# Routed experts in blocks of 128 tokens, tokens stationary, the next step's expert numbers loaded behind each first product

## The chip, the cores and the metric

One Trainium2 chip, one of its cores. The metric is the device time of one launch in microseconds (us). A time is the median of three runs; the profile is one further execution. A core has five engines that run their own instruction streams and wait for each other on semaphores: TensorE (PE; its weight loads are PEld), VectorE (DVE), ScalarE (ACT), GpSimd (POOL) and SyncE (SP), which issues most DMAs.
## The reference

Linear attention with a gate, a layer norm, then a mixture of 16 experts of which each token takes 4, a shared expert, and a second layer norm. 8 batches of 512 tokens, 256 features, float32.

```
x  = layernorm(x + (sigmoid(x Wg + bg) * attn(elu(q)+1, elu(k)+1, v)) Wo + bo)
s  = softmax(x gate_w^T)               # 16 scores in 4 groups; the 2 best groups, in them the 4 best experts
y  = sum over the 4 chosen experts e of s[e] * (silu(x w1[e]) * (x w3[e])) w2[e]
z  = (silu(x ws1) * (x ws3)) ws2       # shared expert, hidden width 256
out = layernorm(x + y + z)
```

An expert has a hidden width of 128: w1 and w3 are 256x128, w2 is 128x256.

## The kernel before

Attention runs batch by batch. Each product that must be exact is made of three float16/bfloat16 products (`product`: high x high, high x low, low x high). Each token's row is written four times into a DRAM region of its experts (`dispatch`, indirect DMAs on GpSimd), one buffer `expert_in` for each of two waves of 4 batches. VectorE's plan (`plan_pairs`) counts the tokens of each expert and cuts the regions into pairs: 256 rows of one expert. Since counts are not multiples of 256, a wave has a fixed number of 48 pairs (32 full ones' worth of tokens, 16 to spare), so 96 steps in all. Unfilled rows are zeroed by DMAs (`fill_spare`, `fill_end`).

A step handles one pair, and all engines run the 96 steps in one pipeline, called the expert stage here:

- SP (`load_xs`) reads the pair's first row from `pair_row` into a register and loads 256 rows into `xs` (four buffers in `kv`); `store_ys` stores the results to `expert_out`.
- PE, step g: `transpose_xs(g + 2)` (four 128x128 transposes into `t_bank`), then `chunk_of(g)`, which loads the expert's number from `pair_chunk` into a register, then `up_pair(g)`: 12 products of 256 columns with the expert's w1 and w3 stationary and the tokens moving, into one bank `h_even` or `h_odd`; then `down_pair(g - 2)`: 6 products of 256 columns with the hidden values stationary.
- ACT and DVE split the transposed tokens into high and low parts (`xst_hi`, `xst_lo`), make silu(h1) * h3 (`pair`, into `bias_heads`), split that too (`wa_hi`, `wa_lo`), and copy results out (`ys_copy`).
- POOL dispatches the second wave's rows during the first wave's steps and gathers the first wave's results (`gather`) during the second's, both paced by the count of products done (`h_ready`). DVE adds the gathered rows (`combine`) and writes the normed rows (`final_norm`).

The loops of PE hold eight steps (`two_groups`). A register does not outlive the loop's body, so the first two steps of a body load the number of the pair two steps back once more for `down_pair`: 10 loads in eight steps, 118 in all (the first body has 8).

After the last step comes a tail: the shared expert of four batches on PE, and the gathers of the second wave.

Of the kernel before, what the change touches and what calls it, by code (L numbers as in the profile page):

```python
# [11 lines left out]
I32 = mybir.dt.int32  # L12
# [5 lines left out]
PLAN_STEPS = 8  # L18
# [14 lines left out]
def attention_and_experts(nc: bass.Bass, x, Wq, bq, Wk, bk, Wv, bv, Wg, bg, Wo, bo,  # L33
# [13 lines left out]
    NPAIR = WT * TOP_K // 2 + E  # L47
    PAIR = 2 * P
    MOST = WB * S // PAIR
    REGION = (MOST + 1) * PAIR  # L50
    SPARE = NPAIR - WT * TOP_K // 2
    SLOTS = E * REGION + SPARE * PAIR
# [3 lines left out]
    PLAN_GROUPS = 7  # L56
    FILL_ROWS = 512
    FILLS = SPARE * PAIR // FILL_ROWS
    FILLED = 16 * (FILLS + E)
    assert (P, KC, TT, E, INTER, SHARED) == (128, 2, 4, 16, 128, 2) and NPAIR == RING * GROUPS_OF_PAIRS  # L60
    assert NB == 8 and WAVES == 2 and PAIRS == 9 and S == 512 and GROUPS_OF_PAIRS == 2 * WB + 4
    assert SPARE * PAIR == FILLS * FILL_ROWS and FILLS == 8
# [8 lines left out]
    with ExitStack() as ctx:  # L71
# [23 lines left out]
        end_zeros = wa_flat[:, 0:PAIR * D // P].rearrange("p (t d) -> p t d", d=D)  # L95
# [10 lines left out]
        gw_sb = sb("gw_sb", [E, D])  # L106
# [3 lines left out]
        k_exp = sb("k_exp", [P, TT, D])  # L110
        bk_hi = sb("bk_hi", [1, D], HI)
# [31 lines left out]
        plan_sb = sb("plan_sb", [P, P + E * E + MOST + NPAIR + E])  # L143
# [3 lines left out]
        pair_no = plan_sb[:, P + E * E + MOST:P + E * E + MOST + NPAIR]  # L147
        region_start = plan_sb[:, P + E * E + MOST + NPAIR:]
# [6 lines left out]
        n_pairs = sb("n_pairs", [P, E])  # L155
        pairs_end = sb("pairs_end", [P, E])
        region_left = sb("region_left", [P, E])
        first_pair = sb("first_pair", [P, E])
# [7 lines left out]
        pair_expert_f = sb("pair_expert_f", [1, NPAIR])  # L166
        pair_row_f = sb("pair_row_f", [1, NPAIR])
        pair_chunk = sb("pair_chunk", [1, WAVES * NPAIR, 1], I32)
        pair_row = sb("pair_row", [1, WAVES * NPAIR, 1], I32)
# [22 lines left out]
        s_pair = kv_heads[:, :, :].rearrange(flat)  # L192
        a_pair = bias_heads[:, :, :].rearrange(flat)
# [6 lines left out]
        last_count_bank = h_banks[0][1]  # L200

# [36 lines left out]
        at_hi_ready, at_lo_ready = sem("at_hi_ready"), sem("at_lo_ready")  # L238
# [21 lines left out]
        def _(sp):  # L260
# [26 lines left out]
            def rows_of(dram, row):  # L287
                return dram[bass.ds(row, PAIR), :].rearrange("(p t) d -> p t d", p=P)
# [5 lines left out]
            def fill_end(w, i):  # L294

                row = sp.value_load(fill_row[0:1, i, :], min_val=0, max_val=SLOTS - PAIR)
                sp.dma_start(rows_of(xs_dram[w], row), end_zeros).then_inc(zero_filled[w], 16)
# [17 lines left out]
            for b in range(2, 5):  # L315
                next_stage(2 * b - 1)
                for i in range(4 * (b - 2), 4 * (b - 1)):
# [1143 lines left out]
```

## Time and profile before

| | |
|---|---|
| median of three runs | 702.73 us (698.27 to 711.99) |
| the profiled execution: own time, span | 701.33 us, 699.6 us |
| busy: PE, PEld | 523.5 us (75%), 358.0 us (51%) |
| busy: DVE, ACT, POOL | 426.7 us (61%), 300.5 us (43%), 289.4 us (41%) |
| granted clock of TensorE, mean of the span | 0.913 of 2.4 GHz |
| DMA | 118.63 MB, mean 170 GB/s |

A row of the timeline gives the start, the duration, the engine, the source line, the operation with its output and input tiles, and in brackets the idle time before it with what ended it; "issue" is idle time in which the engine waited for nothing that the profile shows. Matmuls are pipelined: what counts is the distance from one start to the next, not the printed duration.

### The profile page before, as it was taken

The page shows a single profiled execution, that of the slowest core. Times are in us where ns is not written, and L with a number is a line of the kernel's source. Part 1 is how long each engine was busy: PE and PEld are TensorE (multiplying, and loading weights), DVE is VectorE, ACT ScalarE, POOL GpSimd, SP SyncE. Part 2 cuts the span into 40 slices and gives each one's busy share as a digit, 9 for nine tenths or more (in the row PEclk, how much of TensorE's full clock was granted, in tenths as well). Part 3 has the DMA queues.
Part 4 walks back from the last instruction along what each step waited for, and adds up shares of the span by engine and source line. Part 5 has one row for each costly group of instructions (what it writes and reads, how often), then busy time and mean ns, then how long its engine had stood idle before and what let it go on. Part 6 is the DMA issues. An engine that isn't in the chain of part 4 may idle for free.

```text
span 699.6 us, 13483 instructions
## 1 busy us (share of the span) xinstructions
PE 523.5 (75%) x3554; PEld 358.0 (51%) x3555; DVE 426.7 (61%) x1200; ACT 300.5 (43%) x659; POOL 289.4 (41%) x334
## 2 busy tenths in 40 slices
PE   1899887779987877978887787788888779773200
PEld 1355544446454446766675566576676556432100
DVE  2447783767655777557764344376767657585384
ACT  2536654435344252546655455465555436121000
POOL 1000126364455330645553300544446350777664
PEclk9999998798998989999999999999999998996555
DMA  7022338284552212677777776577777763333332
GB/s 192 25 76 77 136 105 286 82 282 134 229 214 76 90 54 60 209 227 236 236 246 254 241 249 207 172 236 225 248 248 233 234 195 136 98 113 123 88 112 98
DMA packets 64091, 118.63 MB, mean 170 GB/s; under 512 B 9760, under 2 KB 23088, under 8 KB 64048
## 3 DMA queue, kind: packets, MB, share of 16 engines
q1 hardware_dynamic: 51216, 84.55, 36.9%
q0 software_dynamic: 12288, 33.57, 15.4%
q8 instruction: 19, 0.31, 0.2%
q14 instruction: 24, 0.20, 0.1%
q10 hardware_dynamic: 544, 0.00, 0.0%
HBM read 55.17 MB, written 62.91 MB: 169 GB/s over the span
## 4 chain that ended last, share of the span: by engine, by line
PE 35%; DVE 18%; issue 17%; POOL 8%; SPq 8%; ACT 6%; DMA 4%; another core or an unknown queue 4%; ACTq 0%; DVEq 0%; POOLq 0%
PE h_even L1149 4%; PE t L1340 4%; PE h_even L1151 3%; PE h_even L1150 3%; PE h_odd L1149 3%; PE h_odd L1151 3%; PE h_odd L1150 3%; PE y L1186 2%; POOL wa_stage L452 2%; SPq L327 2%; POOL q_fm L452 2%; POOL gate L452 2%; DMA kv<-expert_in 1%; DVE x_all L1055 1%
## 5 line engine op out<-in xcount | busy, mean ns | idle before, releaser
L440 POOL DMA_INDIRECT expert_in<-x_all,slots x128 | 131.3, 1026 | 112.8 <-PE h_odd L1151 45.0
L452 POOL DMA_INDIRECT wa_stage<-expert_out,result_of x64 | 62.8, 981 | 28.1 <-issue 17.9
L1340 PE MATMUL t<-ident,kv 128*128 128x128 f32 x384 | 60.3, 281 | 16.2 <-DMA kv<-expert_in 11.4
L452 POOL DMA_INDIRECT q_fm<-expert_out,result_of x32 | 32.4, 1012 | 89.5 <-DMA expert_out<-q_exp 64.6
L1044 DVE TENSOR_TENSOR wa_lo<-bias_heads,wa_hi 128x256 bf16<-128x256 f32 x96 | 40.4, 421 | 47.2 <-ACT wa_hi L642 35.4
L426 POOL TENSOR_SCALAR neg_mean<-mv 128x4 f32<-128x4 f32 x16 | 4.7, 292 | 154.1 <-DVE mv L699 154.0
L1149 PE MATMUL h_even<-xsT_hi,we_hi 128*128 128x256 f16 x192 | 55.1, 287 | 10.8 <-issue 10.1
L1340 PEld LDWEIGHTS t<-ident,kv 128*128 128x128 f32 x384 | 45.4, 145 | 23.2 <-issue 11.5
L1151 PE MATMUL h_even<-xsT_hi,we_lo 128*128 128x256 f16 x192 | 54.8, 285 | 1.7 <-issue 1.7
L1150 PE MATMUL h_even<-xsT_lo,we_hi 128*128 128x256 bf16 x192 | 54.8, 285 | 1.3 <-issue 1.3
L1025 DVE TENSOR_TENSOR xsT_lo<-t,xsT_hi 128x512 bf16<-128x512 f32 x72 | 49.5, 688 | 9.9 <-ACT xsT_hi L617 6.8
L617 ACT ACTIVATE xsT_hi<-t 128x512 f16<-128x512 f32 x72 | 42.1, 586 | 14.7 <-PE t L1340 11.2
L642 ACT ACTIVATE wa_hi<-bias_heads 128x256 f16<-128x256 f32 x96 | 39.7, 414 | 19.4 <-DVE bias_heads L1036 14.1
L1186 PE MATMUL y<-wo_sb,gated 128*128 128x256 f32 x128 | 34.4, 429 | 13.5 <-DVE gated L686 13.5
L1036 DVE TENSOR_TENSOR bias_heads<-h_even,kv_heads 128x256 f32<-128x256 f32 x48 | 20.1, 419 | 33.8 <-ACT kv_heads L634 31.7
L1036 DVE TENSOR_TENSOR bias_heads<-h_odd,kv_heads 128x256 f32<-128x256 f32 x48 | 20.1, 420 | 32.6 <-ACT kv_heads L634 29.5
L452 POOL DMA_INDIRECT gate<-expert_out,result_of x32 | 31.6, 989 | 17.8 <-PE h_even L1151 8.9
L529 ACT ACTIVATE kv<-h_even 128x256 f32<-128x256 f32 x32 | 12.4, 386 | 61.5 <-PE h_even L1151 54.6
L1186 PEld LDWEIGHTS y<-wo_sb,gated 128*128 128x128 f32 x128 | 27.5, 218 | 20.6 <-DVE gated L686 15.8
L624 ACT ACTIVATE k_exp<-y 128x512 f32<-128x512 f32 x48 | 28.7, 598 | 20.4 <-PE y L1373 11.5
L634 ACT ACTIVATE kv_heads<-h_odd 128x256 f32<-128x256 f32 x48 | 18.3, 382 | 42.6 <-remote 21.4
L624 ACT ACTIVATE q_exp<-y 128x512 f32<-128x512 f32 x48 | 28.7, 598 | 17.6 <-PE y L1373 12.5
(222 smaller groups left out, 1523.0 us busy)
## 6 DMA issues: line engine op xcount, KB each, us to landing
kv<-expert_in SPq DMA_DIRECT2D x96, 256.0 KB
expert_out<-k_exp SPq DMA_DIRECT2D x48, 256.0 KB
expert_out<-q_exp SPq DMA_DIRECT2D x48, 256.0 KB
expert_in<-wa_stage SPq DMA_DIRECT2D x16, 512.0 KB
expert_in<-wa_stage SPq DMA_DIRECT2D x32, 256.0 KB
stage<-in_L_ffn_w SPq DMA_DIRECT2D x48, 128.0 KB
x_in<-in_L_attn_x SPq DMA_DIRECT2D x8, 512.0 KB
out<-gated SPq DMA_DIRECT2D x8, 512.0 KB
```

What stands on the lines that cost most here:

```text
L440: pool.indirect_dma_start(xs_dram[b // WB], bass.IndirectOffsetOnAxis(ap=slots[:, b, t, j:j + 1], axis=0), x_all[:, b, t, :], None).then_i ...
L452: pool.indirect_dma_start(y_got[i][:, j, :], None, ys_dram[w], bass.IndirectOffsetOnAxis(ap=result_of[:, b, t, j:j + 1], axis=0)).then_inc ...
L617: act.activation(xsT_hi[r][:, :, :], t_bank[r % 2][:, :].rearrange("p (c n) -> p c n", c=KC), ACT.Copy).then_inc(xst_hi_ready, 1)
L624: act.activation(ys[r][:, :, :], y_bank[r % 2][:, :].rearrange("p (t d) -> p t d", t=2), ACT.Copy).then_inc(ys_copied, 1)
L1025: dve.tensor_tensor(xsT_lo[r][:, :, :], t_bank[r % 2][:, :].rearrange("p (c n) -> p c n", c=KC), xsT_hi[r][:, :, :], ALU.subtract).then_in ...
L1036: dve.tensor_tensor(a_pair, h_banks[r % 2][0][:, 2 * P:], s_pair, ALU.mult).then_inc(pair_a_ready, 1)
L1044: dve.tensor_tensor(aT_lo[r % 2][:, :], a_pair, aT_hi[r % 2][:, :], ALU.subtract).then_inc(at_lo_ready, 1)
L1149: pe.matmul(dst, sta_hi, mov_hi, start=start, stop=False)
L1150: pe.matmul(dst, sta_hi, mov_lo, start=False, stop=False)
L1151: return pe.matmul(dst, sta_lo, mov_hi, start=False, stop=stop)
L1186: last = pe.matmul(y_bank[h][:, (t % 2) * D:(t % 2 + 1) * D], gated[:, c, t * P:(t + 1) * P], wo_sb[:, c, :], start=c == 0, stop=c == KC - 1)
L1340: last = pe.transpose(t_bank[r % 2][:, c * 2 * P + i * P:c * 2 * P + (i + 1) * P], xs[r][:, i, c * P:(c + 1) * P], ident[:, :])
```

## The change

Blocks of 128 rows replace pairs of 256. A wave has 80 blocks (64 full ones' worth, 16 to spare); a step takes two of them, block p and block p + 40, which in general belong to two experts. A wave has 40 steps, the whole 80. Since one step has two experts, the tokens become the stationary operand and the expert's w1 and w3, side by side, the moving one: again 12 products of 256 columns in each step. The hidden values then come out with tokens on the partitions, so that two more transposes (`turn_a`, into the second bank of the pair) turn them before they are split; splitting moves one step later on ACT (`at_hi`) and DVE (`at_lo`). `transpose_xs` writes its columns at a stride of two, which sorts the two blocks.

Each step needs two expert numbers (`chunks_of`) and two row numbers (`load_xs`). TensorE loads the two numbers of step g + 1 behind `up_pair(g)`; in the first two steps of a body it also loads those of step g - 2 again, and a body's first step loads its own two at the body's start: 20 loads in eight steps, 196 in all (the first body has 16).

Besides: the plan runs over 80 blocks with 16 experts and has nine steps in place of eight; `fill_spare` writes 8 times 512 rows in place of 16; the results' rows are numbered anew (`place_results` has five parts); dispatches and gathers are paced to 40 steps; the norm of the first three batches' rows moves from DVE to ACT (`final_norm`), between the steps of the second wave, with a wait on GpSimd (`out_ready`) that keeps it from overwriting the scales.

```diff
             def load_xs(w, p, r, first=False):
-                row = sp.value_load(pair_row[0:1, NPAIR * w + p, :], min_val=0, max_val=SLOTS - PAIR)
+                rows = [sp.value_load(tile_row[0:1, h, NPAIR * w + p, :], min_val=0, max_val=SLOTS - P) for h in range(2)]
                 if not first:
                     sp.wait_ge(xs_transposed, NPAIR * w + p - RING + 1)
-                sp.dma_start(xs[r][:, :, :], rows_of(xs_dram[w], row)).then_inc(xs_loaded[r], 16)
+                for h in range(2):
+                    sp.dma_start(xs[r][h * P // 2:(h + 1) * P // 2, :, :],
+                                 rows_of(xs_dram[w], rows[h])).then_inc(xs_loaded[r], 16)
...
                         gather(TT * b + t)
-                        if b > 0 and t == (1 if w == 0 else TT - 1):
+                        if b > 0 and t == (2 if w == 0 else TT - 1):
+                            if 1 < b <= EARLY + 1:
+                                pool.wait_ge(out_ready, b - 1)
                             rstd_of(NB + b - 1)
...
-                act.activation(s_pair, h_banks[r % 2][0][:, 0:2 * P], ACT.Silu).then_inc(pair_silu_ready, 1)
+                act.activation(s_pair[:, :, :], h_pair[r % 2][:, :, 0, :], ACT.Silu).then_inc(pair_silu_ready, 1)
+                if late(g, 1):
+                    at_hi(g - 1, (r - 1) % RING)
                 if r >= 2:
                     ys_copy(g - 2, r - 2, group)
                 elif late(group, 1):
                     ys_copy(g - 2, r + 2, group - 1)
-                act.wait_ge(pair_a_ready, g + 1)
-                if late(g, 2):
-                    act.wait_ge(ys_ready, g - 1)
-                act.activation(aT_hi[r % 2][:, :], a_pair, ACT.Copy).then_inc(at_hi_ready, 1)
...
+            for p in range(NPAIR):
+                pair(NPAIR + p, p % RING, GROUPS_OF_PAIRS + p // RING, p < NPAIR - 2)
+                b, t = (p - NORM_PAIR) // 9, (p - NORM_PAIR) % 9
+                if 0 <= b < EARLY and t < TT:
+                    final_norm(b, t)
...
-            def chunk_of(g):
-                return pe.value_load(pair_chunk[0:1, g, :], min_val=SHARED, max_val=NCH - 1)
-
-            def up_pair(g, r, chunk):
+            def chunks_of(g):
+                return [pe.value_load(tile_chunk[0:1, h, g, :], min_val=SHARED, max_val=NCH - 1) for h in range(2)]
+
+            def up_pair(g, r, chunks):
                 if late(g, 2):
                     pe.wait_ge(pair_a_ready, g - 1)
-                for k in range(2):
+                for h, chunk in enumerate(chunks):
+                    tok = slice(h * P, (h + 1) * P)
                     for c in range(KC):
-                        cols = slice((c * 2 + k) * INTER, (c * 2 + k + 1) * INTER)
-                        last = product(h_banks[r % 2][0][:, k * PAIR:(k + 1) * PAIR],
-                                       we_hi[:, chunk, cols], we_lo[:, chunk, cols],
-                                       xsT_hi[r][:, c, :], xsT_lo[r][:, c, :], c == 0, c == KC - 1)
+                        cols = slice(c * 2 * INTER, (c + 1) * 2 * INTER)
+                        last = product(h_banks[r % 2][0][:, h * 2 * INTER:(h + 1) * 2 * INTER],
+                                       xsT_hi[r][:, c, tok], xsT_lo[r][:, c, tok],
+                                       we_hi[:, chunk, cols], we_lo[:, chunk, cols], c == 0, c == KC - 1)
                 last.then_inc(h_ready, 1)
+            def turn_a(g, r):
+                pe.wait_ge(pair_a_ready, g + 1)
+                if late(g, 2):
+                    pe.wait_ge(at_lo_ready, g - 1)
+                for h in range(2):
+                    last = pe.transpose(turned_a[r % 2][:, h * P:(h + 1) * P], a_pair[:, h, :], ident[:, :])
+                last.then_inc(a_turned, 1)
...
-                chunks = []
+                chunks = [chunks_of(RING * q)]
                 for i in range(2 * RING):
                     g, r = RING * q + i, i % RING
                     pe.wait_ge(xst_lo_ready, g + 1)
                     if not (last and i >= 2 * RING - 2):
                         transpose_xs(g + 2, (r + 2) % RING, q + 1 + (i + 2) // RING)
-                    chunks.append(chunk_of(g))
                     up_pair(g, r, chunks[i])
+                    if i < 2 * RING - 1:
+                        chunks.append(chunks_of(g + 1))
+                    if i >= 1 or late(q, 1):
+                        turn_a(g - 1, (r - 1) % RING)
                     if i >= 2:
                         down_pair(g - 2, (r - 2) % RING, chunks[i - 2])
                     elif late(q, 1):
-                        down_pair(g - 2, (r - 2) % RING, chunk_of(g - 2))
+                        down_pair(g - 2, (r - 2) % RING, chunks_of(g - 2))
```

What stands in a row on TensorE in the second step of a body, from the x transposes to the start of `down_pair`. A load of one number is an ISA row (its address), a TENSOR_LOAD and two ISA rows (the number taken, its bounds). Before:

```order
L1340 MATMUL t<-ident,kv 128x128 x4
L1345 ISA
L1345 TENSOR_LOAD pair_chunk
L1345 ISA x2
L1149 ISA
L1149 MATMUL h_odd<-xsT_hi,we_hi 128x256
...
L1151 MATMUL h_odd<-xsT_hi,we_lo 128x256
L1345 ISA
L1345 TENSOR_LOAD pair_chunk
L1345 ISA x2
L1367 ISA
L1367 MATMUL y<-we_hi,wa_hi 128x256
```

and now (the second pair of loads stands in a body's first two steps alone):

```order
L1366 MATMUL t<-ident,kv 128x128 x4
L1174 ISA
L1174 MATMUL h_odd<-we_hi,xsT_hi 128x256
...
L1176 MATMUL h_odd<-we_hi,xsT_lo 128x256
L1370 ISA
L1370 TENSOR_LOAD tile_chunk
L1370 ISA x3
L1370 TENSOR_LOAD tile_chunk
L1370 ISA x2
L1393 MATMUL h_even<-ident,bias_heads 128x128 x2
L1370 ISA
L1370 TENSOR_LOAD tile_chunk
```

No load stands between the transposes and the up products any more; two, and in two of eight steps four, stand between the up products and the down products, and the two transposes of `turn_a` are new.

SP, one step's load. Before:

```order
L327 TENSOR_LOAD pair_row
L327 ISA x2
L329 REGISTER_ALU
L330 ISA
L330 DMA kv<-expert_in 128x512
```

and now:

```order
L331 TENSOR_LOAD tile_row
L331 ISA x2
L331 TENSOR_LOAD tile_row
L331 ISA x2
L335 ISA
L335 DMA kv<-expert_in 64x512
L335 ISA
L335 DMA kv<-expert_in 64x512
```

One load of a number and one DMA became two of each; the bytes of a step are the same.

## Rows read from the trace of the kernel before

**Rows 1.** Stages (before, during, after the 96 steps): us, busy of each engine, PEclk, DMA
```profile
0.00:274.30 274.30, 218.89 (x1214) 126.44 (x1215) 173.33 (x562) 121.51 (x258) 89.15 (x114) 0.93 0.40 133
274.30:585.30 311.00, 257.33 (x2079) 205.14 (x2080) 185.11 (x464) 164.89 (x377) 127.55 (x136) 0.96 0.70 223
585.30:699.60 114.30, 47.24 (x263) 26.44 (x261) 68.26 (x176) 14.07 (x26) 72.72 (x84) 0.73 0.35 111
```

**Rows 2.** Timeline of TensorE, first and last up products of the stage
```profile
274.33 0.39 PE L1149 MATMUL h_even<-xsT_hi,we_hi 128*128 128x256 f16 x1 [0.26 <-issue]
...
274.73 0.42 PE L1151 MATMUL h_even<-xsT_hi,we_lo 128*128 128x256 f16 x1
274.94 0.42 PE L1149 MATMUL h_even<-xsT_hi,we_hi 128*128 128x256 f16 x1
...
585.67 0.27 PE L1367 MATMUL y<-we_hi,wa_hi 128*128 x1
```

**Rows 3.** Timeline of TensorE, a step with one load: up, down, next up
```profile
307.33 0.28 PE L1149 MATMUL h_odd<-wa_hi,we_hi 128*128 128x256 f16 x1
...
308.65 0.27 PE L1367 MATMUL y<-we_hi,wa_hi 128*128 x1
...
309.74 0.27 PE L1149 MATMUL h_even<-xsT_hi,we_hi 128*128 128x256 f16 x1
```

**Rows 4.** The same for a step with two loads, a body's second
```profile
325.57 0.28 PE L1149 MATMUL h_odd<-xsT_hi,we_hi 128*128 128x256 f16 x1
...
326.78 0.27 PE L1151 MATMUL h_odd<-xsT_hi,we_lo 128*128 128x256 f16 x1
327.48 0.28 PE L1367 MATMUL y<-we_hi,wa_hi 128*128 x1 [0.42 <-issue]
...
328.68 0.28 PE L1149 MATMUL h_even<-xsT_hi,we_hi 128*128 128x256 f16 x1
```

**Rows 5.** TensorE's register instructions by line: count, ns min/median/max, first and last start
```profile
L1345 PEldq FUSED_REGOPS  x218: 4/151/165, 273.9 to 583.3; - x109
L1345 PEldq TENSOR_LOAD <-pair_chunk x118: 16/308/997, 273.4 to 583.0; - x118
...
L1149 PEldq FUSED_REGOPS  x384: 3/46/692, 274.2 to 584.3; - x192
```

**Rows 6.** What TensorE waited for in the expert stage: us, times, longest
```profile
PE t L1340 <- DMA kv<-expert_in: 11.4, 9, 3.8
PE h_even L1149 <- issue: 10.1, 25, 0.9
PE y L1367 <- issue: 9.0, 18, 1.2
PE h_odd L1149 <- issue: 7.5, 17, 0.8
```

**Rows 7.** Timeline of SP's queue where `fill_end` runs beside the steps
```profile
400.55 0.36 SPq L330 DMA_DIRECT2D kv<-expert_in  x1
401.77 0.33 SPq L297 DMA_DIRECT2D expert_in<-wa_stage  x1
402.28 0.33 SPq L334 DMA_DIRECT2D expert_out<-q_exp  x1
403.71 0.36 SPq L330 DMA_DIRECT2D kv<-expert_in  x1
```

**Rows 8.** Timeline of VectorE, two operations of the first wave's plan
```profile
234.27 0.29 DVE L828 TENSOR_TENSOR stage<-total,plan_sb 128x128 f32<-128x128 f32 x1
...
235.91 0.94 DVE L844 TENSOR_TENSOR stage<-plan_sb,pairs_end 1x768 f32<-1x768 f32 x1
```

**Rows 9.** The chain that ended last, a piece in the attention stage
```profile
144.94 5.68 DMA stage<-in_L_ffn_w
```

**Rows 10.** Two stretches of the expert stage, columns as in rows 1
```profile
369.40:372.70 3.30, 1.23 (x10) 0.69 (x7) 3.20 (x7) 2.73 (x7) 2.50 (x3) 1.00 0.70 238
372.80:376.10 3.30, 2.92 (x14) 2.11 (x15) 0.69 (x1) 0.34 (x2) 1.25 (x2) 0.50 0.88 287
```

More of the change, by code:

```diff
@@ L316, in _ @@
                 next_stage(2 * b - 1)
-                for i in range(4 * (b - 2), 4 * (b - 1)):
+                for i in range(3 * (b - 2), min(3 * (b - 1), WAVES * FILLS)):
                     fill_spare(i)
@@ L360, in _ @@
             group(0, 0, first=True)
-            with sp.Fori(0, 3) as q2:
+            with sp.Fori(0, 2) as q2:
                 group(0, 2 * q2 + 1)
@@ L625, in ys_copy, with final_norm @@
                                ACT.Copy).then_inc(ys_copied, 1)
+            def final_norm(b, t):
+                if t == 0:
+                    act.wait_ge(rstd_ready, NB + b + 1)
+                    if b > 0:
+                        act.wait_ge(out_stored, 16 * b)
+                last = act.activation(o_sb[:, t, :], x_all[:, b, t, :], ACT.Identity, bias=shift[:, t:t + 1],
+                                      scale=rstd[:, t:t + 1])
+                if t == TT - 1:
+                    last.then_inc(out_ready, 1)
             def pair(g, r, group, ahead=True):
@@ L1026, in xst_lo, with pair @@
                                   xsT_hi[r][:, :, :], ALU.subtract).then_inc(xst_lo_ready, 1)
-            def pair(g, r, ahead=True, add=None, norm=None, whole=True, part=None):
+            def pair(g, r, ahead=True, add=(), part=None):
                 if ahead:
@@ L1073, in final_norm, with group @@
                     last.then_inc(out_ready, 1)
-            def group(q, b=None, tiles=(), norm=None, whole=True, parts=(), last=False):
+            def group(q, parts=()):
                 for r in range(RING):
-                    add = [(b, i // TOP_K, i % TOP_K) for i in tiles[r]] if tiles else None
-                    pair(RING * q + r, r, not (last and r >= 2), add, norm, whole,
-                         parts[r] if r < len(parts) else None)
-            q1 = GROUPS_OF_PAIRS
+                    pair(RING * q + r, r, part=parts[r] if r < len(parts) else None)
             xst_lo(0, 0)
@@ L1429, in _plan_constants @@
 def _plan_constants(np, token_tiles, experts):
[L1432 removed]
+    tiles = token_tiles * TOP_K + experts
     before = np.triu(np.ones((P, P)), 1)
     up_to_e = np.tril(np.ones((experts, experts))).reshape(1, -1)
[L1435 to L1438 removed]
+    starts = P * np.arange(token_tiles).reshape(1, -1)
+    tile_no = np.arange(tiles).reshape(1, -1)
+    region_start = 1 + P * (token_tiles + 1) * np.arange(experts).reshape(1, -1)
+    rows = [np.broadcast_to(a, (P, a.shape[1])) for a in (before, up_to_e, starts, tile_no, region_start)]
     return np.concatenate(rows, axis=1).astype(np.float32)
```

209 lines of the change are left out of this document (104 added, 105 removed).

## The prediction

> **What bounds the kernel now.** I read the windows by stage first [rows 1]. The 96 steps fill 311.0 of 699.6 us, and in them PE is busy 83%, more than any other engine (DVE 185 us, ACT 165, POOL 128); the DMA share is 0.70. So the stage belongs to TensorE's stream, and the reader should ask what makes a step. It runs from the first up product at 274.33 to the first down product behind the last up at 585.67 [rows 2]: 311.3 us, 3.24 us a step.
>
> The timeline has two clean kinds of step. In a step with one load, starts are 0.109 us apart all through: 22 products and transposes, 2.41 us from one up to the next (307.33 to 309.74) [rows 3]. The load hides there, because matmuls handed over earlier are still running. In a step with two loads the distance is 3.11 us (325.57 to 328.68): behind the last up product at 326.78 the next start would be due at 326.89, and it comes at 327.48, "issue" [rows 4]. What stands between is one load of a number, on a quiet queue. Hence the reading on which all rests: **TensorE's sequencer hands over nothing while it loads a number**; a load costs the step 0.70 us (3.11 less 2.41) once no matmuls are left in the queue, and standing behind an up product does not hide it.
>
> Loads are not all alike: the TENSOR_LOAD itself has a median of 0.308 us but goes up to 0.997 [rows 5]; the mean of its 118 durations is 0.436, 0.128 above the median.
>
> By these terms the stage before is 96 x 2.41 = 231, plus 22 loads beyond one a step x 0.70 = 15, plus 118 x 0.128 = 15: 262 us. The other 50 are waits: for rows to arrive (11.4 us) and "issue" ahead of up and down products, where a load found the queue empty (10.1, 9.0, 7.5) [rows 6], the change of waves, and small ones.
>
> **The change part by part.** *Steps.* 80 in place of 96, each again with 18 products of 256 columns and four x transposes, plus two transposes of `turn_a`. Loads: two a step and 36 more, 196 in place of 118.
>
> *A step's price.* The nearest row is the step with two loads, 3.11 us [rows 4]. Added are the two transposes, 2 x 0.109 = 0.22, and one more set of address sums, since the down products have two experts: two register instructions at the 46 ns of [rows 5], 0.09. That is 3.42. The sum:
> - 80 x 3.42 = 274
> - 36 further loads x 0.70 = 25
> - the spread of the load times, 196 x 0.128 = 25
> - waits: of the 50 us before I keep 12. Rows will be early, since TensorE takes them more slowly; stalls of loads are in the terms above; the change of waves and stray "issue" stay. Bounds 0 and 50.
>
> 336 us, against 311.3: **+25 us**. The gain of 16 steps (16 x 3.24 = 52) is more than eaten by 78 more loads and by every step having the price of a two-load step.
>
> *Loads behind the up product.* Moved out from before the up products, they no longer meet the four transposes (0.44 us) that covered a part of the single load; they now meet the end of the up products. TensorE is never far ahead, as the loads use up whatever lead it had. The place therefore changes little; the count decides. Bounds: nothing exposed (rival 1), or 0.31 to 1.0 us of TENSOR_LOAD each [rows 5]; I take the mean, being that of all 118.
> The Trainium skill (DMA: Bandwidth & Descriptors, section "Latency and other measured facts") gives tensor_load a floor of about 600 ns. The median of 0.308 us here is under it, and the measurement decides; by the page's figure the third term would be 196 x 0.29 = 57, and the forecast some 32 us higher.
>
> *ACT and DVE.* Splitting the hidden values a step later gives the chain turn, `at_hi`, `at_lo`, down a whole step of some 4 us. ACT needs 165/96 = 1.7 us a step and DVE 1.9 [rows 1]; both stay under 3.42, also with `final_norm` on ACT (12 operations) and adding on DVE in 40 steps rather than 48. Costed at nothing; the cover is TensorE's longer step. Without it each would cost what exceeds a step.
>
> *New waits.* ACT waits in `final_norm` for GpSimd's scales and for the output's store; behind it on ACT stand the next step's `xst_hi` and silu, for which TensorE waits. The scales follow the last added row by four steps, some 16 us, and the stores run two steps ahead; nothing, and if the cover fails three stalls of a few us, in the 50. GpSimd's `out_ready` wait stands ahead of gathers that are paced two steps apart: nothing.
>
> *SP.* A step now has two loads and three DMAs. The row for this exists: where `fill_end` runs beside the steps, SP also issues two loads and three DMAs, and needs 3.16 us from one to the next (400.55 to 403.71) [rows 7]. That is under 4.0, so SP follows. In the 16 steps with `fill_end` it has a third load and fourth DMA, 1.2 us (400.55 to 401.77): 4.4 us, 0.3 a step over TensorE's, 5 us; they are in the 12.
>
> *Ahead of the stage.* The plan's four operations over pairs grow from 768 to 1280 elements: 0.94 us each [rows 8] becomes 1.57, +2.5, and the count (0.29) doubles its elements: +2.8 in all, on VectorE, which TensorE awaits there. Half of the spare fills go; the one piece of the chain that is a stage load of DMA is 5.68 us [rows 9], but those loads are issued ahead of the fills: -1, between 0 and -6.
>
> *The tail* (114.3 us [rows 1]) keeps its gathers and shared expert: 0.
>
> Sum: 25 + 2.8 - 1 = +26.4, so 701.33 becomes 727.7; the profiled execution lies 1.4 under the median, and I forecast the median at **728 us**.
>
> **The rivals.** *1. The loads are hidden.* If the sequencer passes products on while a number is on its way, TensorE needs 24 x 0.109 = 2.62 us a step, and SP with 3.16 becomes the bound: 80 x 3.2 + 16 x 1.2 = 275 us, -36. It would come out at 667 to 670 us. It speaks for this that one-load steps show no gap at all [rows 3]; against it that the load in [rows 4], in just the place where all will stand, leaves 0.59 us empty. It decides if that gap vanishes.
> The Trainium skill (Advanced Engine Details and Errata, section "Sequencer Loop") says that other engine instructions can be read and queued while the sequencer's own code carries out a control instruction. By that rule this rival would win; the gap of 0.59 us in [rows 4] speaks against it here.
>
> *2. Loads stay quick.* With TensorE slower, fewer DMAs run at a time; if all loads take the median, the third term falls away, and if the waits go too, the forecast loses 25 + 12: 691 to 703 us, no difference to see. The wide spread in [rows 5] in a stage that is never without DMA speaks against it.
>
> *3. The clock falls.* In a body's first two steps four loads follow each other with next to no matmuls for some 2.5 us. In [rows 10] TensorE ran 10 matmul rows in 3.3 us and the granted clock then was 0.5, that is 1.2 GHz, in the next 3.3. There starts are 0.21 us apart (274.73 to 274.94) [rows 2], so that 24 of them need 5.1 us, 1.1 over the forecast's step of 4.05 or so. A few such steps hide in the time that TensorE idles anyhow; were half of the 80 steps like that, it would cost 40 x 1.1 = 44: 771 us.
>
> **How the numbers follow.** The forecast 0.70; rival 1 0.09; rival 2 0.13; rival 3 0.08. The forecast's own bounds come from the spread (loads at 0.35 rather than 0.436: -17; at 0.5: +13), the waits (-12, +38, hardly all) and the fills (-5): 702 to 752. That leaves out rival 1, most of 2 and most of 3, 2 in 10 with the forecast's own tails; so the range is 702 to 752. Within 2% of 702.73 (688.7 to 716.8, about what a measurement of this kernel can tell from no change) lie rival 2 and the low tenth of the forecast: 0.22. Faster: rival 1 and a rest, 0.10. Slower: 0.68.
>
> **What would show it.** In the profile of the changed kernel: a distance of about 3.4 to 4 us between up products in a body's later steps and about 5 in its first two, "issue" ahead of the transposes of `turn_a` as the largest idle time of PE, 196 TENSOR_LOADs on TensorE with a mean near 0.43 us, few waits for DMA, and a stage of about 336 us. The prediction is wrong if the up products come under 3.3 us apart, if the largest idle time of PE ends with DMA or with ACT's scales, or if the tail or the stretch ahead moves by more than 5 us.

## The result and the profile after

The changed kernel takes 760.35 us (median of ten runs, 753.3 to 765.06) against 701.5 us for the kernel before (ten runs, 697.44 to 711.99): a ratio of 1.083, 95% interval 1.078 to 1.088. It is slower, as forecast, but by 59 us where 26 were forecast, and outside the range of 702 to 752. The profiled execution took 751.66 us with a span of 749.9 us. Some executions of a kernel run 1.5% or more above its fastest, and the ratios leave them out; the profiled ones of e7 and e18 below and two of the four of e9 are of that kind.

The windows by stage of the changed kernel, with the columns of [rows 1], say where:

```profile
0.00:276.80 276.80, 217.83 (x1215) 125.59 (x1217) 176.69 (x571) 121.53 (x257) 91.37 (x114) 0.94 0.35 109
276.80:635.20 358.40, 254.47 (x1893) 199.46 (x1892) 160.40 (x401) 145.71 (x326) 126.28 (x136) 0.91 0.53 165
635.20:749.90 114.70, 49.25 (x259) 27.02 (x256) 66.86 (x171) 13.76 (x26) 72.64 (x84) 0.72 0.35 110
```

By the measure of [rows 2] the stretch ahead and the tail grew by 2.5 and 1.1 us. All else is the expert stage: it runs from 276.79 to 634.86, 358.1 us, against 311.3 before and 336 forecast. In it PE is busy 71%, less than before (83%): the engine that was to set the pace waits more.

TensorE's timeline in a quiet step, one of those that answer to [rows 4] (up, last up product, transposes of `turn_a`, down, next up):

```profile
354.76 0.27 PE L1174 MATMUL h_odd<-we_hi,wa_hi 128*128 x1
...
355.96 0.27 PE L1176 MATMUL h_odd<-we_hi,wa_lo 128*128 x1
356.88 0.41 PE L1393 MATMUL h_even<-ident,bias_heads 128*128 128x128 f32 x2 [0.65 <-issue]
357.12 0.27 PE L1174 MATMUL y<-we_hi,wa_hi 128*128 x1
...
358.22 0.27 PE L1174 MATMUL h_even<-we_hi,xsT_hi 128*128 x1
```

This is as forecast: 3.46 us a step, with the gap behind the last up product. But it is a quiet step: the 53 steps behind the first two of a body (the first body left out) have a median of 3.9 us and a mean of 4.4. And three of them take 2.62 to 2.78 us, next to the 24 x 0.109 = 2.62 of a step without any gap: there both loads hid. The loads of numbers, beside [rows 5], and what TensorE waited for from 274 to 632 us, beside [rows 6]:

```profile
L1370 PEldq TENSOR_LOAD <-tile_chunk x196: 3/306/989, 274.2 to 631.4; - x196
```

```profile
PE t L1366 <- DMA kv<-expert_in: 21.2, 11, 3.5
PE h_odd L1393 <- issue: 19.5, 24, 1.7
PE y L1174 <- issue: 12.9, 14, 1.5
PE h_even L1393 <- issue: 11.9, 16, 1.6
PE y L1174 <- DVE wa_lo L1082: 11.6, 10, 1.7
PE h_even L1393 <- DVE bias_heads L1070: 8.1, 2, 7.0
```

"Issue" ahead of `turn_a` (19.5 + 11.9) is the largest, as forecast, though it stands in 40 of 80 steps only. But the wait for rows grew from 11.4 to 21.2 us, where few were forecast, and so did two waits for DVE: over the whole stage those for `wa_lo` come to 17.6 us and those for `bias_heads` to 9.9, where the kernel before has 0.6 and 1.8. SP's queue where it also fills, which answers to [rows 7]:

```profile
433.64 1.18 SPq L335 DMA_DIRECT2D kv<-expert_in  x2
435.66 0.54 SPq L303 DMA_DIRECT2D expert_in<-wa_stage  x1
436.38 0.45 SPq L340 DMA_DIRECT2D expert_out<-q_exp  x1
438.68 1.16 SPq L335 DMA_DIRECT2D kv<-expert_in  x2
```

A turn is 5.04 us (433.64 to 438.68), not 4.4; and a DMA of 64 partitions occupies the queue for 0.54 us, where one of 128 took 0.33 [rows 7]. What SP waited for in the stage (276 to 635 us):

```profile
SPq L340 <- ACT q_exp L638: 19.9, 6, 10.6
SPq L340 <- ACT k_exp L638: 9.4, 8, 3.1
SPq L377 <- DMA expert_in<-wa_stage: 0.9, 1, 0.9
```

SP waits 30.2 us of 358.1; the rest, 328 us, is its own turns: 4.10 us a step. (Counted from load to load, less the waits, a turn takes 4.12 us on average without a fill and 5.53 with one; behind the last load SP only stores.) The forecast's step of TensorE is 336/80 = 4.20. So there are two streams of nearly the same length, and the question for the runs is which of them holds the stage.

### The profile page after: what moved, and what is told of

It reads as the page before. It is cut to its first block, busy times and chain, and to the rows that moved or that the text cites. A ratio compares the mean times of both kernels' runs of the same rounds, so it can differ in the third digit from the quotient of the medians.

```text
span 749.9 us, 13371 instructions
## 1 busy us (share of the span) xinstructions
PE 521.6 (70%) x3362; PEld 352.1 (47%) x3363; DVE 403.9 (54%) x1142; ACT 281.0 (37%) x607; POOL 290.3 (39%) x334
## 4 chain that ended last, share of the span: by engine, by line
PE 32%; issue 19%; DVE 14%; SPq 12%; POOL 6%; another core or an unknown queue 6%; ACT 5%; DMA 4%; ACTq 0%; DVEq 0%; POOLq 0%
SPq L331 4%; SPq L335 4%; PE t L1366 3%; PE h_even L1174 3%; PE h_even L1176 3%; PE h_even L1175 3%; PE h_odd L1174 2%; PE h_odd L1175 2%; PE h_odd L1176 2%; PE y L1211 2%; DVE x_all L1091 2%; POOL q_fm L458 2%; PE y L1174 2%; PE h_even L1220 2%
## 5 line engine op out<-in xcount | busy, mean ns | idle before, releaser
L1174 PE MATMUL y<-we_hi,wa_hi 128*128 (+1 forms) x192 | 54.9, 286 | 38.0 <-issue 13.8
L1366 PE MATMUL t<-ident,kv 128*128 128x128 f32 x320 | 54.9, 299 | 32.3 <-DMA kv<-expert_in 21.2
L1059 DVE TENSOR_TENSOR xsT_lo<-t,xsT_hi 128x512 bf16<-128x512 f32 x60 | 41.3, 690 | 59.8 <-ACT xsT_hi L625 44.0
L1176 PE MATMUL y<-we_hi,wa_lo 128*128 (+1 forms) x192 | 54.7, 285 | 0.0
L1175 PE MATMUL y<-we_lo,wa_hi 128*128 (+1 forms) x192 | 54.6, 285 | 0.0
L625 ACT ACTIVATE xsT_hi<-t 128x512 f16<-128x512 f32 x60 | 35.9, 600 | 37.2 <-PE t L1366 35.4
L1174 PE MATMUL h_even<-we_hi,xsT_hi 128*128 x160 | 49.4, 309 | 0.3 <-issue 0.3
L1175 PE MATMUL h_even<-we_lo,xsT_hi 128*128 x160 | 49.3, 308 | 0.0
L1176 PE MATMUL h_even<-we_hi,xsT_lo 128*128 x160 | 49.0, 306 | 0.0
L1174 PEld LDWEIGHTS y<-we_hi,wa_hi 128*128 128x128 f16 x192 | 19.3, 101 | 50.4 <-issue 45.8
L658 ACT ACTIVATE kv_heads<-h_even 128x256 f32<-128x256 f32 x40 | 15.5, 387 | 71.7 <-remote 43.0
```

Source lines behind the costliest of these rows:

```text
L625: act.activation(xsT_hi[r][:, :, :], t_bank[r % 2][:, :].rearrange("p (c n) -> p c n", c=KC), ACT.Copy).then_inc(xst_hi_ready, 1)
L1059: dve.tensor_tensor(xsT_lo[r][:, :, :], t_bank[r % 2][:, :].rearrange("p (c n) -> p c n", c=KC), xsT_hi[r][:, :, :], ALU.subtract).then_in ...
L1174: pe.matmul(dst, sta_hi, mov_hi, start=start, stop=False)
L1175: pe.matmul(dst, sta_hi, mov_lo, start=False, stop=False)
L1176: return pe.matmul(dst, sta_lo, mov_hi, start=False, stop=stop)
L1366: last = pe.transpose(turned[:, :, i], xs[r][:, i, c * P:(c + 1) * P], ident[:, :])
```

## Experiments

Ratios are to the kernel before, run on the same chip beside each kernel (it took 703 to 709 us there). Stages are measured as above, in the profiled execution. What lies ahead of the stage takes 271 to 286 us (e13: 331), so the stage says more than the total.

| run | what it is | us | ratio, 95% | stage, us |
|---|---|---|---|---|
| after | the change | 760.35 | 1.083, 1.078 to 1.088 | 358.1 |
| e1 | TensorE: one load for two numbers | 748.04 | 1.064, 1.052 to 1.076 | 349.6 |
| e2 | TensorE: loads without checks | 747.66 | 1.066, 1.056 to 1.075 | 353.1 |
| e3 | SP: one load for two numbers | 753.34 | 1.078, 1.066 to 1.091 | 361.3 |
| e4 | TensorE: one load in a body | 756.17 | 1.082, 1.071 to 1.092 | 353.0 |
| e5 | SP: one load in four steps | 739.79 | 1.048, 1.037 to 1.059 | 344.8 |
| e6 | e4 and e5 | 691.59 | 0.982, 0.973 to 0.991 | 292.2 |
| e7 | e6, stores issued by ACT | 705.98 | 0.993, 0.988 to 0.998 | not compared |
| e8 | before, both light | 703.35 | 0.993, 0.988 to 0.997 | 310.4 |
| e9 | e5, TensorE's loads spread | 706.65 | no interval (707.16 beside it) | 305.6 |
| e10 | e5, two unchecked loads behind up | 703.33 | 0.996, 0.992 to 1.000 | 306.6 |
| e11 | loads ahead of the up products | 766.11 | 1.082, 1.077 to 1.087 | 369.4 |
| e12 | before without checks | 694.57 | 0.984, 0.979 to 0.989 | 301.7 |
| e13 | e4, dispatches early | 804.47 | 1.140, 1.133 to 1.146 | 352.3 |
| e14 | e6, TensorE written out | 683.79 | 0.965, 0.960 to 0.970 | 287.0 |
| e15 | SP's half undone, another DMA form; the second block's results left out | 907.19 | 1.281, 1.269 to 1.292 | 506.5 |
| e16 | before and SP's half | 791.0 | 1.117, 1.113 to 1.121 | 399.0 |
| e17 | before and 96 more loads on TensorE | 731.25 | 1.032, 1.027 to 1.038 | 337.4 |
| e18 | before in the form of e14 | 680.57 | 0.959, 0.953 to 0.966 | not compared |

**One bound at a time: e1 to e4.** Each makes loads of numbers cheaper on one engine. `numbers`, here and below, loads several numbers into registers with one TENSOR_LOAD.

```diff
 # e1 and e3 (there with tile_row on SP): the two numbers side by side, one load
-tile_chunk = sb("tile_chunk", [1, 2, WAVES * NPAIR, 1], I32)
+tile_chunk = sb("tile_chunk", [1, WAVES * NPAIR, 2], I32)
-return [pe.value_load(tile_chunk[0:1, h, g, :], min_val=SHARED, max_val=NCH - 1) for h in range(2)]
+return numbers(mybir.EngineType.PE, tile_chunk[0:1, bass.ds(g, 1), :], SHARED, NCH - 1)
 # e2: as in the change, without the two register instructions that check bounds
+return [nc.values_load(tile_chunk[0:1, h, g, :], ..., skip_runtime_bounds_check_because=...) for h in range(2)]
 # e4: at a body's start, 20 numbers with one unchecked load
+chunks = chunks_of(RING * q - older, 2 * RING + older)
```

> The two expert numbers of a step stand side by side in tile_chunk, and TensorE reads both with one load (98 loads in place of 196); each number keeps its own bounds check. Theory T (the forecast's: TensorE's loads make the step, SP follows): from one load's start to the next the trace of the changed kernel has 0.66 us, of which some 0.2 stay for the second number's check, so 98 x 0.45 = 44 us go: 751.7 becomes about 708. Theory S (SP's queue is the second bound: its turn has 3.45 us without a wait, 5.05 with a fill, against TensorE's quiet step of 3.3 to 3.5): only the body's first two steps and the steps of the second wave gain, about half: 725 to 735, and TensorE's waits for DMA grow above 33 us.

> TensorE still loads 196 numbers, but without the two register instructions behind each that check its bounds. Theory T with a load's price in the load itself: 196 x 0.17 (the printed length of the check) = 33 us at most, 720; with the price in the whole sequence (0.66 us from start to start, 0.31 of it the load): 196 x 0.3 = 59 us, 693. Theory S: TensorE's step falls below SP's turn, and the gain stops at about 725.

> SP reads the two row numbers of a step with one load; TensorE is left as it is. Theory T: nothing outside the 16 steps with fills, where SP's turn falls from 5.05 to about 4.6: 744 to 750. Theory S: SP's turn falls from 3.45 to about 3.0 and from 5.05 to 4.6, TensorE's waits for rows fall from 33 us (the sum of its gaps ahead of the x transposes) to about 12, and the time to 725 to 732.

> TensorE loads all numbers of a body's eight steps (20, with those of the two steps before) with one load at the body's start and without bounds checks: 10 loads in all. Theory T: a step has 24 starts x 0.109 = 2.6 us and register sums of 0.1 to 0.2, so 80 x 2.8 plus 20 us of waits gives a stage of 245 in place of 358 us: about 640. Theory S: SP's turns set the pace, 64 x 3.45 + 16 x 5.05 = 302 us and the change of waves of some 8: about 700 to 705, with DMA ahead of the x transposes as the largest wait of TensorE.

Measured: 748, 748, 753 and 756 us. Theory T's numbers for the three edits of TensorE (708, 693 to 720, 640) are far off; theory S's were met by none of the four either. e1 and e2 come out 2% under the change, with 9 and 5 us off the stage. The most telling is e4: of 196 loads 10 are left, and the time is that of the changed kernel. Its stage is 353.0 us, 5 less than the change's, and began 9 us later; what PE and SP waited for in it:

```profile
PE t L1366 <- DMA kv<-expert_in: 78.5, 49, 4.5
```

```profile
SPq L340 <- ACT q_exp L638: 8.6, 4, 5.2
SPq L340 <- ACT k_exp L638: 3.9, 2, 3.2
SPq L377 <- DMA expert_in<-wa_stage: 1.0, 1, 1.0
```

TensorE now waits for rows, and SP waits for almost nobody, 13.5 us in 353: (353.0 - 13.5)/80 = 4.24 us a step are SP's own. So SP by itself makes a stage of 353 us. In e3 one load of two numbers was no cheaper than two: its median on SP is 0.70 us, where a single one has 0.28 in the changed kernel; the stage, 361.3 us, did not fall.

**SP light, then both: e5 to e8.** SP reads eight row numbers with one unchecked load; e8 does the like on both engines of the kernel before.

```diff
-rows = [sp.value_load(tile_row[0:1, h, NPAIR * w + p, :], ...) for h in range(2)]
+got = numbers(mybir.EngineType.SP, tile_row[0:1, bass.ds(NPAIR * w + RING * q, RING), :], 0, SLOTS - P)
 # e7, in ACT's pair(g): the store of step g - 3, SP's taken out
+act.wait_ge(ys_copied, NPAIR * w + p + 1)
+act.dma_start(ys_dram[w]...[p], ys[r][:, :, :]).then_inc(ys_stored[r], 16)
```

> SP reads the eight row numbers of four steps (and the four of their fills) with one load each and without bounds checks; the DMAs stay, TensorE keeps its 196 loads. SP's turn should fall from 3.45 to about 2.2 us (two DMAs with their sums 1.3, the store 0.6, a quarter of a load 0.25), with its stalls to 2.8. Theory S2 (SP and TensorE's loads are two bounds of nearly the same height, 4.45 us a step by the run without TensorE's loads, 4.2 by the forecast's sum): with SP out of the way the forecast's sum for TensorE's loads comes out, a stage of 330 to 340 us and 725 to 735. Theory C (the longer chain turn, at_hi, at_lo, down, or the waits of ACT and DVE, hold both): no change, 748 to 756.

> The edits of the run with one load in a body on TensorE and of the one with one load in four steps on SP together. Theory S2: both bounds fall, TensorE to 2.6 to 2.8 us a step, SP to 2.8; 80 x 2.9 and 25 us of waits are a stage of 257 in place of 358: 645 to 665, below the kernel before. Theory C: above 735.

> As the run with both light, and the results' stores are issued by ACT, one step after the copy, in place of SP. If SP is still the bound there (its turn loses 0.6 us): 20 to 40 us less than that run. If TensorE is: the same within 5 us. If ACT's turns become late, since a store waits for the copy: slower than that run by up to 80 x 0.3 = 24 us.

> The kernel before with the same two edits: one load without checks in a body on TensorE (10 or 8 numbers, 12 loads in place of 118), one in four steps on SP. Theory S2: its 50 us of waits and 30 us of further loads and their spread shrink to about 20; 96 x 2.45 plus 20 are 255 in place of 311: 645 to 655. If the two forms then stand level, what the change lost is the number loads alone. Theory C has no say here.

e5: with SP out of the way (it waits 100 us of its 345) the stage is 344.8 us, beside a forecast of 336 for TensorE's stream alone; the time was 740 where 725 to 735 were expected. So TensorE's sum stood within 9 us. e6: both together take 0.10 off the ratio (1.083 to 0.982), where e4 alone took 0.001 and e5 alone 0.035. Theory C fell. The 645 to 665 of S2 was missed too: the quiet step is 2.62 us as expected, but at the starts of bodies TensorE stands empty for up to 2.8 us, 15.6 in all ("issue" ahead of the x transposes), and it waits 20 us for `bias_heads` of DVE. SP, which waits 74 us of the 292, is no bound in e6; taking its stores away (e7) gained nothing, and the time rose by 1 to 2%, with intervals that overlap. e8 gained under 1%, far from the 50 us expected: its single load in a body is dear (below).

**Where the load stands: e9 to e11, and the checks alone: e12.**

```diff
 # e9 (inside up_pair, one load after each half), e10: both behind the up product; e9 and e10 unchecked and with e5's SP
+    if h == 0:
+        got = [chunk_of(g + 1, 0)] if fetch else None
 # e11, the change with checked loads of its own step
+chunks.append(chunks_of(g))
 up_pair(g, r, chunks[i])
-if i < 2 * RING - 1:
-    chunks.append(chunks_of(g + 1))
 # e12, the kernel before: both value_load's without bounds checks
```

> SP light as before (one load in four steps). TensorE has 196 unchecked loads again, one after the first six up products and one after the last six, each for the next step. In the run with one load in a body, each body's start stands empty for some 3 us (branch, a load of 1.6 us, the restart), 9 times. If a load of 0.31 us hides behind products handed over earlier, the step is 2.62 us and the body's start gets short: 691 less 15 to 25, 665 to 678. If each load shows some 0.3 us wherever it stands: 80 x 0.5 = 40 us more, less the body's start: 705 to 715.

> As the run with spread loads, but both unchecked loads behind the last up product, where the change has them. In the run without checks the gap ahead of the transposes of turn_a was 0.33 us a step on average: 80 x 0.3 = 24 us over the spread form; 690 to 705. If the place does not count, the same as spread within 5 us.

> The changed kernel with checked loads of the step's own two numbers ahead of its up products, as the kernel before has its one. Theory S2: SP's turn of 4.45 us still stands, so the time stays within 755 to 768 whatever TensorE's order is. If the place counts: the loads ahead meet the four transposes (0.44 us) and nothing else, two numbers of 0.66 us make the step 3.5 to 3.7, and the time changes by 80 x 0.2 = 16 us to either side.

> The kernel before with its single loads as they are, on TensorE and SP, but without the bounds checks. By the forecast's terms the 22 further loads of TensorE (15 us) shrink to half and the waits of 10 to 9 us ahead of up and down products with them: 15 to 20 us less, 685 to 695. If number loads cost the kernel before next to nothing, as the run of it with one load in a body suggests: within 5 us of before.

The place counts for little. Spread and behind have stages of 305.6 and 306.6 us, so spreading hid nothing there; these two executions took 703.34 and 701.39 us. Ahead (e11) has a ratio of 1.082, beside 1.083 for the change; but its stage is 11 us longer, with 81 us of "issue" ahead of up and down products, so ahead is no better and may be a little worse.

The checks do count. e10 is e5 without TensorE's checks, and its stage is 306.6 us in place of 344.8: 38 us for 196 checks, 0.195 us each. That is more than the loads themselves cost there, as e6, with 186 loads fewer, is only 14 us shorter still. The same edit on the change (e2), where SP's turns stand beside it, took 5 us off the stage. e12 takes 12.6 us off the kernel before (707.16 to 694.57).

**Each half of the change alone, on the kernel before: e16 and e17.**

```diff
 # e16: SP reads the row number twice and loads the pair in two DMAs of 64 partitions
-sp.dma_start(xs[r][:, :, :], rows_of(xs_dram[w], row)).then_inc(xs_loaded[r], 16)
+for h in range(2):
+    sp.dma_start(xs[r][h * P // 2:(h + 1) * P // 2, :, :],
+                 xs_dram[w][bass.ds(rows[h] + h * P, P), :].rearrange("(p t) d -> p t d", t=2)
+                 ).then_inc(xs_loaded[r], 16)
 # e17: one more load of the number behind each up product
 up_pair(g, r, chunks[i])
+chunk_of(g)
```

> The kernel before with SP's half of the change alone: two loads of the row number (the same number twice) and two DMAs of 64 partitions in each step, the same bytes. Theory T: SP's turn of 3.16 to 3.45 us stands against 3.24 us a step, so 0 to 20 us: 700 to 722. Theory S2: SP's turn with its stalls is 4.3 us, 5.05 and more with a fill: 80 x 4.3 + 16 x 5.3 + 10 = 440 in place of 311 at the most; with fewer stalls, 3.45 and 5.05, 367: 755 to 830.

> The kernel before with one more load of the step's number on TensorE, behind the up product, in each of the 96 steps (214 loads in place of 118). The forecast's price of 0.70 us a load: 67 us more, 770. If the loads fall into waits that are there anyhow (50 us of the 311): 30 to 40 us more, 735 to 742. If a load behind the up product hides: no change.

SP's half alone costs 83 us (708.14 to 791.0), and the stage grew by 88; the forecast had priced it at nothing. In its stage SP waits 15.2 us of 399, (399.0 - 15.2)/96 = 4.00 us a step its own (in the kernel before it waits 70.7 of 311, and its own are 2.5), and SP's queue has the largest share of the chain on the page; TensorE waits for rows:

```profile
SPq 30%; issue 20%; PE 17%; DVE 16%; DMA 5%; ACT 4%; POOL 4%; another core or an unknown queue 4%; ACTq 0%; DVEq 0%; POOLq 0%
```

```profile
PE t L1343 <- DMA kv<-expert_in: 74.6, 60, 3.5
```

96 more loads on TensorE cost 23 us (708.14 to 731.25), 0.24 us each and not 0.70. The gap ahead of the down products stands in the trace:

```profile
PE y L1367 <- issue: 41.2, 74, 1.9
```

But it stands in 74 of 96 steps and has 0.56 us each, 32 us more than before [rows 6]; and the stage grew by 26, so that 6 came out of other waits.

**Why SP's turn is 4.1 us: e13.** SP's instructions without a stall take 3.5 us, 5.04 with a fill. In the trace of e4 SP stands still for some 0.7 us (0.60 to 0.85, in an instruction other than a load or a DMA, or between two) 84 times in the stage, 74 times in that of the change. 62 of the 84 touch an indirect DMA of GpSimd; as these are about 1 us long and fill 34% of the stage, that alone proves little. e13, on e4, lets the second wave's dispatches go ahead of the steps:

```diff
-                if i > 0:
-                    pool.wait_ge(h_ready, 2 * i)
                 dispatch(rows[first + TOP_K * i:first + TOP_K * (i + 1)])
```

> On the run with one load in a body on TensorE (SP's turns make the step there, 4.45 us on average though its instructions take 3.45): GpSimd's dispatch of the second wave no longer waits for the steps, so its 64 indirect DMAs follow each other in the first 70 us of the stage. Theory G (an indirect DMA on GpSimd holds SP's queue up by some 0.7 us now and then): SP's turns outside the first 70 us and ahead of the gathers fall to 3.45, with a fill to 5.05, and rise in the first 70 us; the total stays within 10 us. Rival H (the 0.7 us come from SP's own loads and DMAs): they stay spread as they were.

Theory G holds where it could be tested. SP's queue in e13, first in a stretch without GpSimd (from 356 to 498 us GpSimd is busy 0.00 us), then among its gathers:

```profile
399.93 1.15 SPq L335 DMA_DIRECT2D kv<-expert_in  x2
...
403.42 1.16 SPq L335 DMA_DIRECT2D kv<-expert_in  x2
...
406.94 1.16 SPq L335 DMA_DIRECT2D kv<-expert_in  x2
...
410.45 1.16 SPq L335 DMA_DIRECT2D kv<-expert_in  x2
...
577.77 1.16 SPq L335 DMA_DIRECT2D kv<-expert_in  x2
...
601.83 1.16 SPq L335 DMA_DIRECT2D kv<-expert_in  x2
```

3.49 to 3.52 us a turn in the first; from 577.77 to 601.83 there are six turns, 4.01 on average. In the whole stretch without GpSimd SP never stands still in this way, where e4 has 29 such pauses in the same 32 turns; these turns take 3.77 us on average without a fill and 5.13 with one, in e4 4.32 and 5.60. That is 16 us gained, and lost again: the two turns up to 357.93 us, next to the last dispatches, take 26 us where e4 needs 13, and the second wave takes 3 us more. So the stage kept its length, 352.3 us. The expected total was missed (804, not 756), as the stage began 45 us later than in e4 (see the last section).

The kernel before has 79 such pauses in its stage. The turn of [rows 7], there 3.16 us, takes 5.11 a little earlier, beside 3.4 us of indirect DMAs:

```profile
388.57 0.36 SPq L330 DMA_DIRECT2D kv<-expert_in  x1
...
393.68 0.00 SPq L330 DMA_DIRECT2D kv<-expert_in  x1
```

**The best forms: e14 and e18, and a run that says little: e15.**

```diff
 # e14, on e6 (e18 the same for the kernel before): no loop on TensorE, 16 numbers behind an up product
-with pe.Fori(1, GROUPS_OF_PAIRS // 2) as q2:
-    two_groups(2 * q2)
+for q2 in range(all_groups // 2):
+    two_groups(2 * q2, last=q2 == all_groups // 2 - 1)
 # e15: one load, one DMA of the first block's rows to both halves of xs; the second block's results are left out
+sp.dma_start(xs[r][:, :, :], rows_of(xs_dram[w], row).unsqueeze(0).to_broadcast([2, P // 2, 2, D])
+             ).then_inc(xs_loaded[r], 16)
```

> As the run with both light, but TensorE's steps are written out rather than looped, so that registers live on: one unchecked load of 16 numbers in eight steps, behind the up product of the step before, none again for the two older steps, no branch. Theory S2: the empty time at 9 body starts, some 3 us each, shrinks to about 1 us: 665 to 680, against 691.6 with loops. If the starts of bodies are not what holds that run: 686 to 697.

> The kernel before in the form of the best run: TensorE's steps written out, one unchecked load of eight numbers in eight steps behind an up product, SP with one load in four steps. 96 x 2.41 = 231 us and 35 to 45 of waits are a stage of 266 to 276 in place of 311: 660 to 672, under the 684 of the changed kernel in that form. If the change of form to blocks of 128 gains as its 16 fewer steps say (80 x 2.62 = 210): 685 to 700.

> The changed kernel with SP's half undone: one load of a row number and one DMA of 128 partitions in each step; both halves of a step take the first block's rows, so the second block's results are left out. TensorE keeps its 196 checked loads. SP's turn falls to the 1.5 to 2.4 us of the kernel before. If the forecast's sum for TensorE is right and only SP was mis-sized: a stage of 336 us, 728 to 735. If the waits that the forecast cut from 50 to 12 us stay too: 740 to 765.

e14, at 684 us, beats both kernels: the starts of bodies were a part of what held e6, 8 us by the medians and 5 by the stages, less than expected. A clean step of it and its windows over the stage:

```profile
425.40 0.27 PE L1189 MATMUL h_odd<-we_hi,xsT_hi 128*128 x1
...
428.02 0.27 PE L1189 MATMUL h_even<-we_hi,xsT_hi 128*128 x1
```

```profile
277.60:564.60 287.00, 232.19 (x1890) 192.09 (x1888) 157.32 (x403) 138.82 (x324) 126.60 (x136) 0.95 0.66 206
```

What still lies between 80 x 2.62 = 210 and 287 us is spread over waits for rows (12.8 us), for `bias_heads` (9.9 and 7.3), for `wa_lo` (7.4), and the change of waves; none was tried. e18, the old pairs in that form, takes 681 us: its interval overlaps that of e14. Blocks of 128 with 16 fewer steps show no gain over pairs of 256 even where loads are few. e15 can't answer its question: the trace gives its one DMA as 1x128 pieces of 2 KB at the destination, where those of the change have 64x1; TensorE waited 130 us for rows, and the store behind it in SP's queue took 2.8 us on average to issue, where it takes 0.4 in the change.

## Why the prediction missed

Point by point:

- *TensorE's quiet step, 3.42 us*: measured 3.46 in quiet steps, but 3.9 as the median of a body's later ones. It was priced from a quiet row: the 22 two-load steps of the kernel before have a median of 3.36 us, not the 3.11 of [rows 4]. *A body's first two, about 5*: 4.3 to 6.5, median 5.2. Right.
- *Loads behind the up product change little by their place*: right within 1 us of the stage for e9 against e10, within 11 for e11 against the change. *The load blocks the handing over*: the gap of 0.65 us stands there in the trace, in half of the steps; e10's unchecked loads still show one, of 0.4 us.
- *Spread of the load times, 25 us*: the mean of the 196 loads is 0.364 us against a median of 0.306, 196 x 0.058 = 11. Too high by 14. The Trainium skill (DMA: Bandwidth & Descriptors, section "Latency and other measured facts") has a floor of about 600 ns for a load; the median of 0.306 us lies under it again, and the measurement decides. By e5 TensorE's stream alone comes to 344.8 us where 336 was forecast: 9 short, although the spread was 14 too high, so by this sum its waits are some 35 us and not the 12 kept. That the sum came so near is in part luck.
- *ACT and DVE, costed at nothing*, a step that failed too. TensorE's step does not cover the later split: for `wa_lo`, which `at_lo` writes, TensorE waits 21.4 us in e5 (13.3 ahead of down products, 8.1 ahead of `turn_a`) and 17.6 in the change, where the kernel before has 0.6. That is most of the 23 us by which the waits were too small.
- ***SP follows*, the step that failed.** The forecast took 3.16 us for SP's turn from [rows 7], 4.4 with a fill, and cut the waits from 50 to 12, as "rows will be early". Even without a stall the turn is 3.5 us, and 5.04 with a fill; with the stalls beside GpSimd's indirect DMAs it is 4.12 and 5.53 on average, as long as TensorE's step. [rows 7] come from a stretch without any of those (GpSimd is busy 0.00 us from 395 to 405), and from DMAs of 128 partitions. SP alone makes 353 us (e4), TensorE alone 345 (e5), both together 358, and with both made light 292 (e6). A delay of either can't be caught up, as the other has hardly any time to spare.
- *The price of a load, 0.70 us*: too high. On the kernel before it came to 0.24 (e17), a gap of 0.56 in three steps of four, and less where other waits shrank; from e5 to e6 the stage lost 52.6 us with 186 loads, 0.28 each, and most of that is the check (e10).
- *The stretch ahead, +1.8, and the tail, 0*: +2.5 and +1.1. Right. ACT's and GpSimd's new waits (for the scales and for `out_ready`) cost nothing that shows.
- *Rival 1*, SP as the bound once loads are hidden, had the right place and the wrong price, 3.2 us a step. The Trainium skill (Advanced Engine Details and Errata, section "Sequencer Loop") has other engine instructions read and queued while a control instruction runs; here the gap of 0.65 us behind the loads speaks against it, in the change as in [rows 4].
- *Rival 2*: the loads were quicker than forecast, with a mean of 0.364 us and not 0.436, but the waits did not go; they grew.
- *Rival 3*: 154 distances between up products are 0.21 us instead of 0.109 in the change (57 before), 1.2 instead of 2.4 GHz, 16 us in all. That is far from half of the 80 steps, so it did not decide as forecast. In e5, which TensorE holds, there are 128, 13 us; whether a part of its 9 us is the clock's was not tested.

In numbers, 751.66 of the profiled run against 727.7: 9 us TensorE's stream, 13 us SP's stalls and turns beside it, 0.7 ahead, 1.1 in the tail. The median lies a further 8.7 above the profiled run; no trace shows where.

## What to carry to other kernels

Price a queue's turn like an engine's step, with each instruction in its new shape and beside the traffic of the other queues, and compare its own time (span less waits), not its share on the chain of waits. When two streams are equally long, taking load off either shows little; take it off both in one run before calling a cost harmless. Numbers that steer addresses were cheapest here read many at a time and without checks of their bounds, with TensorE's loop written out: that, and not the size of the blocks, made both forms faster than the kernel before (e14, e18). Checks alone were worth 38 us where TensorE held the stage, and 5 where SP stood beside it.

## What the runs showed that was not expected

Indirect DMAs on GpSimd hold up SP's queue: in the 142 us of e13 without them SP has no pause of some 0.7 us, in the same turns of e4 29, and a turn takes 3.77 us there in place of 4.32. Why is not shown.

Many dispatches in a row went with more. In e13 ACT and DVE stand from 272 to 315 us, in which GpSimd issues indirect DMAs 1.27 us apart up to 309.5; the profile can't name what released them, so the cause is not shown:

```profile
272.00:315.00 43.00, 7.61 (x13) 1.25 (x12) 0.00 (x1) 0.00 (x0) 28.68 (x30) 0.50 0.26 93
```

```profile
DVE x_all L1034 <- remote: 43.3, 1, 43.3
```

A DMA of 64 partitions occupies SP's queue for longer than one of 128, 0.47 to 0.54 us against 0.33 to 0.36, though a load has half the bytes.

Loads of several numbers on TensorE, each row from another run: two numbers with one load (e1), 16 (e14), 20 (e4), 10 (e8, in the kernel before):

```profile
L1370 PEldq TENSOR_LOAD <-tile_chunk x98: 13/548/1650, 280.4 to 628.7; - x98
```

```profile
L1385 PEldq TENSOR_LOAD <-tile_chunk x10: 96/1110/1482, 275.3 to 538.8; - x10
```

```profile
L1370 PEldq TENSOR_LOAD <-tile_chunk x10: 1294/1516/2048, 283.8 to 608.2; - x10
```

```profile
L1359 PEldq TENSOR_LOAD <-pair_chunk x12: 801/3020/5032, 272.2 to 557.6; - x12
```

After the first number (0.306 us) each further one adds 0.05 to 0.24 us, but the load of 10 in e8 has a median of 3.02 us. It goes with 25.6 us of "issue" ahead of the x transposes in 12 places, where e6 has 15.6 in 9, and may be why e8 gained so little; what makes it so long stays open.
